# A two-layer transformer block on 8 cores: layer-norm means, variances and rounded maxima in other instructions, and ScalarE's squares of sequence 1 behind the folded weights

## The chip, the cores and the metric

The kernel runs on all 8 cores of one Trainium2 chip. Each core works alone on two of the 16 sequences; no data passes between cores. The metric is the device time in microseconds of the slowest core, as the median of several executions. The cores' engines are PE (TensorE), DVE (VectorE), ACT (ScalarE), POOL (GpSimd) and SP (SyncE, which only issues transfers here).

## What is computed

From the reference, cut to what matters:

```python
x = x + _layernorm(attn(_layernorm(x), W_down, tokeys, toqueries, tovalues, W_unify, b_unify))
x = x + _layernorm(ffn(_layernorm(x), Wqkv, q_scale, k_scale, Wo, ln_g, ln_b, W1, b1, W2, b2))
```

`x` is (16, 256, 128): 16 sequences of 256 tokens with 128 features. `_layernorm` subtracts the mean over the features and divides by sqrt(variance + 1e-5). `attn` is one attention layer of 16 heads of 8 features whose projections act on `x @ W_down`; its softmax is taken over all 256 keys. `ffn` is a stack of 6 layers, each a windowed attention (16 heads of 64, windows of 32 tokens, rotary tables) and a gated feed-forward part.

## The kernel before

A core holds its two sequences as 4 tiles of 128 tokens; sequence `c` has the tiles `2c` and `2c + 1` (`LN_TILES` = 2). Every engine has its own instruction list, written out by hand in one function per engine, and the lists meet in semaphores. So the order on an engine is the order in which the helper functions are called, and a waiting instruction holds up everything behind it on that engine.

The program has three stages.

**The start.** SP issues the loads; ACT issues two more (`w_down`, `parts`). PE first runs three matmuls as a warm-up, then folds the projection weights (`a_fold_weights`, L383 and L385), which needs the loads counted by `in_fold` (`w_down`, `qk_pad`, `v_block`). DVE forms the layer norm of sequence `c` with `ln_centre(c)`, `ln_variance(c)` and `a_scale_x(c)`: a sum over the features (L1443), the mean (L1444), the centred values (L1445), the sum of the squares (L1451), the variance (L1452), and the scaled values (L1461). ACT squares the centred values (`ln_square`, L915), and POOL takes the power -1/2 of the variance (`ln_power`, L1244). Between these POOL clears buffers with MEMSET: `band` (L1263, L1264) before `ln_power(0)`, and half of `k_bd` (L1261, two instructions) after each `ln_power`.

ACT's list at this place is: the squares of sequence 0, the squares of sequence 1, then `a_take_weights` (L921 twice, L924: the folded weights from PSUM to SBUF) and `a_take_x(0)` (L929: the turned tokens of sequence 0). PE turns the tokens (`a_turn_x`, L397) and then projects the first group of heads (`a_project(0)`, L415), which waits for `a_xt_sb` and `a_w_sb`, that is for L929 and L924.

**The slots of the first layer.** Eight items (2 sequences x 4 groups of heads) pass through `a_slot`. For each item PE projects (L415), ACT rounds the upper part (`a_upper_parts`, L937), DVE splits (`a_split`, L1471 and L1472), PE forms scores, DVE takes row maxima (L1488), rounds them (`a_cut_max`, L1499 to L1501), lowers the queries, PE forms the scores again, ACT takes exponentials and PE mixes the values. `a_project(1)` waits for the split of item 0, `a_project(2)` for that of item 1.

**The six layers.** 24 units (layer x sequence x tile) run through a software pipeline, from about 85 us to the end.

The helper `then` makes DVE wait for its own instruction before the next one:

```python
then(red(stat_sum[:, rows], resid[:, rows, :], X, ALU.add))
then(ts(stat_mean[:, rows], stat_sum[:, rows], 1.0 / DIM, None, ALU.mult))
tt(ln_xc[:, rows, :], resid[:, rows, :], wide(stat_mean, rows), ALU.subtract).then_inc(ln_centred, 1)
```

Here `ts` is TENSOR_SCALAR, `tt` TENSOR_TENSOR, `red` TENSOR_REDUCE, and `stt` (below) SCALAR_TENSOR_TENSOR: (in0 op scalar) op in1.

Of the kernel before, what the change touches and what calls it, by code (L numbers as in the profile page):

```python
# [16 lines left out]
P = 128  # L17
# [50 lines left out]
def build(nc, x, w_down, qk_pad, v_block, w_unify, b_unify, w_qkv, w_o, scales, w1, w2, columns,  # L68
# [7 lines left out]
    with ctx:  # L76
        def sb(name, shape, dt=f32):
            return ctx.enter_context(nc.sbuf_tensor(name, shape, dt))

        def sem(name):  # L80
            return ctx.enter_context(nc.semaphore(name))
# [7 lines left out]
        mask_b = sb("mask_b", [P, 2, CHUNK_HEADS, HEAD_DIM], bf16)  # L89
        neg_half = sb("neg_half", [P, 1])  # L90
        stat_sum = sb("stat_sum", [P, SEQS * TILES])
        stat_mean = sb("stat_mean", [P, SEQS * TILES])
        stat_ss = sb("stat_ss", [P, SEQS * TILES])
        stat_var = sb("stat_var", [P, SEQS * TILES])
        stat_rstd = sb("stat_rstd", [P, SEQS * TILES])
# [111 lines left out]
            [sem(f"{name}{i}") for i in range(2)]  # L207
            for name in ("in_q", "in_k", "in_v", "in_o", "in_scales", "in_w1", "in_w2"))
        const_ready, zero_ready, dve_step = sem("const_ready"), sem("zero_ready"), sem("dve_step")
        ln_centred, ln_squared, ln_var = sem("ln_centred"), sem("ln_squared"), sem("ln_var")  # L210
        ln_rstd = sem("ln_rstd")
        stream_ready = sem("stream_ready")
        seq_summed, seq_centred, seq_squared = sem("seq_summed"), sem("seq_centred"), sem("seq_squared")
        seq_ss_done, seq_var_done, seq_rstd_done = sem("seq_ss_done"), sem("seq_var_done"), sem("seq_rstd_done")
# [693 lines left out]
        def _(act):  # L908
            av = nc.scalar.activation

            def ln_square(c):

                act.wait_ge(ln_centred, c + 1)
                rows = slice(c * LN_TILES, (c + 1) * LN_TILES)
                av(ln_sq[:, rows, :], ln_xc[:, rows, :], ACT.Square).then_inc(ln_squared, 1)  # L915
# [81 lines left out]
            act.dma_start(w_down_sb, w_down).then_inc(in_fold, 16)  # L997
            act.dma_start(parts_at[:, :], parts).then_inc(in_first, 16)
            nc.scalar.preload_act_table_set("natural_log_exp_and_others")
            for c in range(SEQS):  # L1000
                ln_square(c)
            a_take_weights()
            a_take_x(0)
            act.wait_ge(in_first, 16 * FIRST_LOADS)
            a_upper_parts(0)
            a_upper_parts(1)
# [228 lines left out]
        def _(pool):  # L1235
# [9 lines left out]

            def ln_power(c):

                pool.wait_ge(ln_var, c + 1)
                rows = slice(c * LN_TILES, (c + 1) * LN_TILES)
                power(stat_rstd[:, rows], stat_var[:, rows], LN_TILES).then_inc(ln_rstd, 1)  # L1250

            def seq_power(n, i):
# [171 lines left out]
        def _(dve):  # L1424
# [10 lines left out]
            def wide(stat, rows):  # L1435

                return stat[:, rows].unsqueeze(2).broadcast_to([P, LN_TILES, DIM])

            def ln_centre(c):
                rows = slice(c * LN_TILES, (c + 1) * LN_TILES)  # L1440

                dve.wait_ge(in_x[c], 16)
                then(red(stat_sum[:, rows], resid[:, rows, :], X, ALU.add))  # L1443
                then(ts(stat_mean[:, rows], stat_sum[:, rows], 1.0 / DIM, None, ALU.mult))  # L1444
                tt(ln_xc[:, rows, :], resid[:, rows, :], wide(stat_mean, rows), ALU.subtract).then_inc(ln_centred, 1)  # L1445

            def ln_variance(c):
                rows = slice(c * LN_TILES, (c + 1) * LN_TILES)

                dve.wait_ge(ln_squared, c + 1)  # L1450
                then(red(stat_ss[:, rows], ln_sq[:, rows, :], X, ALU.add))  # L1451
                ts(stat_var[:, rows], stat_ss[:, rows], 1.0 / DIM, EPS, ALU.mult, ALU.add).then_inc(ln_var, 1)  # L1452

            def a_scale_x(n):

# [36 lines left out]
            def a_cut_max(i):  # L1492


                dve.wait_ge(a_maxed, 2 * i + 2)
                if i >= 2:
                    dve.wait_ge(a_max_ps, i - 1)
                to = a_nmax[:, i % 2, :, :].rearrange("p t (j r) -> p j t r", j=A_PER_GROUP)
                then(nc.vector.tensor_copy(a_max_hi[:, :, :], a_max[:, :, :]))  # L1499
                nc.vector.tensor_copy(to[:, :, :, A_MAX_ROW], a_max_hi[:, :, :].bitcast(f32))  # L1500
                tt(to[:, :, :, A_MAX_ROW + 1], a_max[:, :, :], a_max_hi[:, :, :].bitcast(f32), ALU.subtract)\  # L1501
                    .then_inc(a_cut, 1)

# [545 lines left out]
```

## Time and profile before

| what | value |
|---|---|
| median of 3 executions | 567.81 us (567.07 to 569.75) |
| the profiled execution | 569.96 us |
| its span on the slowest core (core 6) | 567.9 us |
| spans of the 8 cores | 561.5 to 567.9 us |
| busy share of the span on core 6 | PE 85%, DVE 78%, ACT 59%, POOL 58% |
| mean granted TensorE clock, core 0 and core 6 | 0.947 and 0.926 |

A span runs from the first to the last instruction of a core; the profiled execution's own time is 2.06 us longer than the span of its slowest core. The granted clock is the share of 2.4 GHz that TensorE was given: in a short stretch it is 1.00 (2.4 GHz) or 0.50 (1.2 GHz). The rows further down come from the timeline (start and duration in microseconds, engine, line, operation, what it writes and reads, how many are merged, and in brackets the idle time before it with what ended it), from the groups of instructions by line, and from busy time by stretch.

### The profile page before, as it was taken

The numbers are of one execution on the slowest core, as the hardware profiler recorded it, in microseconds if no ns is written. First come the engines' busy times: TensorE is split into PE (matmuls) and PEld (weight loads), VectorE is DVE, ScalarE is ACT, GpSimd is POOL, SyncE is SP. The second block draws the span as 40 slices with busy tenths as digits, with TensorE's granted clock in tenths as the row PEclk, the third lists the DMA queues.
The fourth block names the chain that finished last, engine by engine and source line by source line (L and its number), as shares of the span: only waits on it lengthen the run. The fifth ranks groups of instructions, "written<-read, shape, count | busy, mean of one in ns | idle before, by whom it ended". The sixth has DMA issues, their size and how long they took to land. (4 is left out here: it accounts for less than half of the span.)

```text
span 567.9 us, 12736 instructions; the slowest of 8 cores (561.5 to 567.9 us)
## 1 busy us (share of the span) xinstructions
PE 484.8 (85%) x4636; PEld 333.2 (59%) x4636; DVE 443.0 (78%) x698; ACT 335.0 (59%) x576; POOL 332.0 (58%) x388
## 2 busy tenths in 40 slices
PE   5798775768899999899998999989999899987764
PEld 2555431445666667667666676756767566655653
DVE  6656448888699888988889888988898888986622
ACT  2246333635676677567775678657776577664542
POOL 7200004886667677667766768757777677766111
PEclk9559559889999999999999999999999999998895
DMA  8920000011014203134031240411414101110110
GB/s 176 271 54 1 0 2 0 2 26 30 18 34 115 78 20 96 35 50 137 11 110 33 41 133 20 115 33 30 129 34 116 33 18 23 33 39 2 38 45 6
DMA packets 24860, 31.06 MB, mean 55 GB/s; under 512 B 4704, under 2 KB 15712, under 8 KB 24800
## 3 DMA queue, kind: packets, MB, share of 16 engines
q1 hardware_dynamic: 24512, 30.19, 20.7%
q8 instruction: 38, 0.62, 0.5%
q14 instruction: 22, 0.18, 0.1%
q10 hardware_dynamic: 288, 0.07, 0.1%
HBM read 18.18 MB, written 0.26 MB: 32 GB/s over the span
## 5 line engine op out<-in xcount | busy, mean ns | idle before, releaser
L1311 POOL TENSOR_TENSOR area<-area 128x1024 f32<-128x1024 f32 x48 | 113.6, 2366 | 45.5 <-DVE area L1681 44.1
L601 PE MATMUL quad<-w_qkv_sb,shifted 128*128 128x512 f32 x192 | 91.7, 602 | 2.7 <-ACT v_sb L1071 1.9
L1319 POOL TENSOR_TENSOR area<-area,rnorm 128x1024 f32<-128x1024 f32 x48 | 91.3, 1902 | 3.4
L644 PE MATMUL rest<-ident_f,area 128*128 128x128 f32 x384 | 61.4, 283 | 13.4 <-DVE k_bd L1695 4.5
L644 PEld LDWEIGHTS rest<-ident_f,area 128*128 128x128 f32 x384 | 44.7, 143 | 46.5 <-issue 32.5
L1325 POOL TENSOR_TENSOR area<-area,row_inv 128x1024 f32<-128x1024 f32 x24 | 45.6, 1901 | 35.3 <-DVE row_inv L1726 35.3
L1029 ACT ACTIVATE area<-quad 128x1024 f32<-128x1024 f32 x48 | 49.1, 1023 | 24.8 <-PE quad L601 20.3
L1681 DVE TENSOR_TENSOR area<-quad,table 128x1024 f32<-128x1024 f32 x48 | 58.3, 1215 | 2.3 <-ACT area L1029 2.3
L1651 DVE TENSOR_REDUCE sumsq<-area 128x16 f32<-128x1024 f32 x48 | 57.9, 1213 | 2.8
L1664 DVE TENSOR_TENSOR area<-quad,table 128x1024 f32<-128x1024 f32 x48 | 58.5, 1218 | 1.3 <-issue 0.4
L701 PE MATMUL rest<-band,v_sb 128*64 128x128 f32 x768 | 57.3, 282 | 1.2 <-DMA band<-probs_t 1.1
L724 PEld LDWEIGHTS rest<-att_t,w_o_sb 128*128 128x128 f32 x384 | 46.3, 192 | 13.4 <-issue 12.1
L673 PE MATMUL rest<-k_bd,area 128*32 128x128 f32 x1536 | 53.6, 282 | 0.0
L765 PE MATMUL quad<-ff_xn,w_sb 128*128 128x128 f32 (+1 forms) x288 | 40.7, 295 | 13.8 <-ACT ff_xn L1105 13.8
L1695 DVE COPY k_bd<-rest 64x512 f32<-64x512 f32 x48 | 33.3, 694 | 23.4 <-PE rest L644 23.2
L601 PEld LDWEIGHTS quad<-w_qkv_sb,shifted 128*128 128x128 f32 x192 | 33.6, 195 | 29.1 <-issue 29.1
L616 PE MATMUL quad<-w_qkv_sb,shifted 128*128 128x512 f32 x96 | 46.7, 610 | 4.0 <-DVE area L1664 4.0
L724 PE MATMUL rest<-att_t,w_o_sb 128*128 128x128 f32 x384 | 47.0, 276 | 3.3 <-DVE y_xc L1791 2.1
L1057 ACT ACTIVATE area<-rest 128x512 f32<-128x512 f32 x48 | 28.6, 595 | 31.8 <-PE rest L644 31.7
L673 PEld LDWEIGHTS rest<-k_bd,area 128*32 128x32 f32 x1536 | 40.1, 112 | 11.6 <-issue 11.4
L765 PEld LDWEIGHTS quad<-ff_xn,w_sb 128*128 128x128 f32 (+1 forms) x288 | 35.3, 190 | 18.2 <-ACT ff_xn L1105 13.1
L1244 POOL TENSOR_TENSOR seq_rstd<-seq_var,neg_half 128x2 f32<-128x2 f32 x4 | 2.8, 691 | 73.5 <-DVE seq_var L1555 73.5
(141 smaller groups left out, 921.3 us busy)
## 6 DMA issues: line engine op xcount, KB each, us to landing
band<-probs_t SPq DMA_DIRECT2D x180, 64.0 KB, 2.0
w_qkv_sb<-in_w_qkv SPq DMA_DIRECT2D x18, 512.0 KB, 8.4
w_o_sb<-in_w_o SPq DMA_DIRECT2D x6, 512.0 KB, 4.6
w_sb<-in_w SPq DMA_DIRECT2D x6, 341.0 KB, 4.5
w_sb<-in_w SPq DMA_DIRECT2D x6, 192.0 KB, 4.5
scales_sb<-in_scales SPq DMA_DIRECT2D x6, 128.0 KB, 5.5
area<-in_qk_pad SPq DMA_DIRECT2D x1, 512.0 KB, 5.0
resid<-in_x SPq DMA_DIRECT2D x2, 128.0 KB, 3.9
```

Of the source, the lines that this page charges most:

```text
L601: last = mm(unit_ps[side][:, i * CHUNK:(i + 1) * CHUNK], shifted[:, seq, tile * P:(tile + 1) * P], w_qkv_sb[:, layer % 2, at:at + CHUNK], ...
L644: last = mm(turn_ps[:, i * P:(i + 1) * P], rotated[:, u % 2, side, at:at + P], ident_f[:, :], start=True, stop=True, is_transpose=True)
L673: last = mm(wide_ps[w * WINDOW:(w + 1) * WINDOW, pair * P:(pair + 1) * P], q_t[:, u % 2, pair, w * WINDOW:(w + 1) * WINDOW], k_bd[:, seq, ...
L701: last = mm(wide_ps[rows, pair * P:(pair + 1) * P], v_sb[:, seq, tile, feats], band[:, u % 2, 0:TILE_WINDOWS, probs_of], start=True, stop= ...
L724: last = mm(out_ps[:, :], w_o_sb[:, layer % 2, pair, :], att_t[:, pair, :], start=pair == 0, stop=pair == PAIRS - 1)
L765: last = mm(to[0:rows, k, :], w1_sb[:, layer % 2, first + k * P:first + k * P + rows], ff_xn[:, :], start=True, stop=True)
L1029: av(squares[:, side, :], unit_ps[side], ACT.Square).then_inc(squared[side], 1)
L1311: tt(rotated[:, u % 2, side, :], rotated[:, u % 2, side, :], by_sin[:, side, :], ALU.add)\
L1319: tt(unit, unit, rnorm[:, side, :].unsqueeze(2).broadcast_to([P, HEADS, HEAD_DIM]), ALU.mult)\
L1651: red(sumsq[:, side, :], by_head(squares[:, side, :]), X, ALU.add).then_inc(summed[side], 1)
L1664: tt(by_head(rotated[:, u % 2, side, :]), by_head(unit_ps[side]), table[:, layer % 2, tile, 2 * side, :].unsqueeze(1).broadcast_to([P, HEA ...
L1681: tt(dst, src[:, :, ::-1, :], tab.unsqueeze(1).broadcast_to([P, HEADS, 2, HEAD_DIM // 2]), ALU.mult)\
```

## The change

Four edits:

1. `ln_centre`: the mean is no longer formed by itself. One SCALAR_TENSOR_TENSOR computes `stat_sum * (-1/128) + resid` in place of TENSOR_SCALAR and TENSOR_TENSOR.
2. `ln_variance` and `ln_power`: the variance's TENSOR_SCALAR goes from DVE to POOL, ahead of the power.
3. ACT: `ln_square(1)` is called after `a_take_weights()` and `a_take_x(0)` in place of ahead of them.
4. `a_cut_max`: a CAST and a COPY become two TENSOR_TENSOR that take the maximum of a value with itself.

```diff
-            for c in range(SEQS):
-                ln_square(c)
+            ln_square(0)
             a_take_weights()
             a_take_x(0)
+            ln_square(1)
             act.wait_ge(in_first, 16 * FIRST_LOADS)
...
             def ln_power(c):
 
+                pool.wait_ge(ln_summed, c + 1)
+                rows = slice(c * LN_TILES, (c + 1) * LN_TILES)
+                ts(stat_var[:, rows], stat_ss[:, rows], 1.0 / DIM, EPS, ALU.mult, ALU.add).then_inc(ln_var, 1)
                 pool.wait_ge(ln_var, c + 1)
-                rows = slice(c * LN_TILES, (c + 1) * LN_TILES)
                 power(stat_rstd[:, rows], stat_var[:, rows], LN_TILES).then_inc(ln_rstd, 1)
...
                 then(red(stat_sum[:, rows], resid[:, rows, :], X, ALU.add))
-                then(ts(stat_mean[:, rows], stat_sum[:, rows], 1.0 / DIM, None, ALU.mult))
-                tt(ln_xc[:, rows, :], resid[:, rows, :], wide(stat_mean, rows), ALU.subtract).then_inc(ln_centred, 1)
+                stt(ln_xc[:, rows, :], wide(stat_sum, rows), -1.0 / DIM, resid[:, rows, :], ALU.mult, ALU.add)\
+                    .then_inc(ln_centred, 1)
...
-                then(red(stat_ss[:, rows], ln_sq[:, rows, :], X, ALU.add))
-                ts(stat_var[:, rows], stat_ss[:, rows], 1.0 / DIM, EPS, ALU.mult, ALU.add).then_inc(ln_var, 1)
+                red(stat_ss[:, rows], ln_sq[:, rows, :], X, ALU.add).then_inc(ln_summed, 1)
...
-                then(nc.vector.tensor_copy(a_max_hi[:, :, :], a_max[:, :, :]))
-                nc.vector.tensor_copy(to[:, :, :, A_MAX_ROW], a_max_hi[:, :, :].bitcast(f32))
+                then(tt(a_max_hi[:, :, :], a_max[:, :, :], a_max[:, :, :], ALU.max))
+                upper = a_max_hi[:, :, :].bitcast(f32)
+                tt(to[:, :, :, A_MAX_ROW], upper, upper, ALU.max)
```

The order on ACT at the start, before (L915 squares, L921 and L924 the folded weights, L929 the turned tokens, L937 the upper parts):

```order
L999 ACT_TABLE_LOAD
L915 ACTIVATE ln_sq<-ln_xc 128x256 x2
L921 ACTIVATE area<-rest 128x512 x2
L924 ACTIVATE area<-rest 128x128
L929 ACTIVATE area<-rest 128x256
L937 ACTIVATE area<-rest,parts_at 128x512 x3
```

and in the changed kernel (the lines stand one lower there):

```order
L998 ACT_TABLE_LOAD
L914 ACTIVATE ln_sq<-ln_xc 128x256
L920 ACTIVATE area<-rest 128x512 x2
L923 ACTIVATE area<-rest 128x128
L928 ACTIVATE area<-rest 128x256
L914 ACTIVATE ln_sq<-ln_xc 128x256
L936 ACTIVATE area<-rest,parts_at 128x512 x3
```

The second square has moved from in front of the three reads of the weights to behind the read of the turned tokens.

The order on DVE in the same place, before (from the first sum over the features to the first split):

```order
L1443 TENSOR_REDUCE stat_sum<-resid 128x2
L1444 TENSOR_SCALAR stat_mean<-stat_sum 128x2
L1445 TENSOR_TENSOR ln_xc<-resid,stat_mean 128x256
L1451 TENSOR_REDUCE stat_ss<-ln_sq 128x2
L1452 TENSOR_SCALAR stat_var<-stat_ss 128x2
L1461 TENSOR_TENSOR area<-ln_xc,stat_rstd 128x256
L1443 TENSOR_REDUCE stat_sum<-resid 128x2
L1444 TENSOR_SCALAR stat_mean<-stat_sum 128x2
L1445 TENSOR_TENSOR ln_xc<-resid,stat_mean 128x256
L1451 TENSOR_REDUCE stat_ss<-ln_sq 128x2
L1452 TENSOR_SCALAR stat_var<-stat_ss 128x2
L1461 TENSOR_TENSOR area<-ln_xc,stat_rstd 128x256
```

and in the changed kernel:

```order
L1444 TENSOR_REDUCE stat_sum<-resid 128x2
L1445 SCALAR_TENSOR_TENSOR ln_xc<-stat_sum,resid 128x256
L1452 TENSOR_REDUCE stat_ss<-ln_sq 128x2
L1461 TENSOR_TENSOR area<-ln_xc,stat_rstd 128x256
L1444 TENSOR_REDUCE stat_sum<-resid 128x2
L1445 SCALAR_TENSOR_TENSOR ln_xc<-stat_sum,resid 128x256
L1452 TENSOR_REDUCE stat_ss<-ln_sq 128x2
L1461 TENSOR_TENSOR area<-ln_xc,stat_rstd 128x256
L1471 SCALAR_TENSOR_TENSOR a_qk<-area,parts_at,rest 128x256
```

Four TENSOR_SCALAR are gone from DVE; nothing has changed its place. The scaled values of sequence 1 (the second L1461) still stand ahead of the first split (L1471).

On POOL the start now reads (`ln_power` is L1249 and L1243 there):

```order
L1265 MEMSET band 128x2560
L1249 ISA
L1249 TENSOR_SCALAR stat_var<-stat_ss 128x2
L1243 TENSOR_TENSOR stat_rstd<-stat_var,neg_half 128x2
L1262 MEMSET k_bd 128x8x288 x2
L1249 TENSOR_SCALAR stat_var<-stat_ss 128x2
L1243 TENSOR_TENSOR stat_rstd<-stat_var,neg_half 128x2
L1262 MEMSET k_bd 128x8x288 x2
```

The two TENSOR_SCALAR of the variances are new; the MEMSETs keep their places.

## Rows read from the trace of the kernel before

**Rows 1.** Spans and mean granted TensorE clock of three of the eight cores

```profile
core 0: 561.5 us, clock 0.947
...
core 4: 563.5 us, clock 0.938
...
core 6: 567.9 us, clock 0.926
```

**Rows 2.** Timeline of PE on core 6 at the start

```profile
6.87 1.98 PE L383 MATMUL rest<-area 128*128 128x512 f32 x4
...
9.96 0.41 PE L397 MATMUL rest<-ident_f,area 128*128 128x128 f32 x2 [0.88 <-DMA ident_f<-in_ident]
13.99 2.08 PE L415 MATMUL rest<-area 128*128 128x256 f32 x4 [3.63 <-ACT area L929]
```

**Rows 3.** Timeline of ACT on core 6 at the start

```profile
12.12 0.42 ACT L915 ACTIVATE ln_sq<-ln_xc 128x256 f32<-128x256 f32 x1 [5.87 <-DVE ln_xc L1445]
12.44 1.06 ACT L921 ACTIVATE area<-rest 128x512 f32<-128x512 f32 x2
...
13.55 0.40 ACT L929 ACTIVATE area<-rest 128x256 f32<-128x256 f32 x1
16.17 0.69 ACT L937 ACTIVATE area<-rest,parts_at 128x512 fp32r<-128x512 f32 x1 [2.23 <-PE rest L415]
```

**Rows 4.** Timeline of DVE on core 6 at the start

```profile
4.00 1.33 DVE L1444 TENSOR_SCALAR stat_mean<-stat_sum 128x2 f32<-128x2 f32 x1
...
6.73 0.17 DVE L1452 TENSOR_SCALAR stat_var<-stat_ss 128x2 f32<-128x2 f32 x1
7.79 0.42 DVE L1461 TENSOR_TENSOR area<-ln_xc,stat_rstd 128x256 f32<-128x256 f32 x1 [0.89 <-POOL stat_rstd L1244]
...
8.57 3.05 DVE L1444 TENSOR_SCALAR stat_mean<-stat_sum 128x2 f32<-128x2 f32 x1
...
14.05 0.42 DVE L1461 TENSOR_TENSOR area<-ln_xc,stat_rstd 128x256 f32<-128x256 f32 x1 [0.87 <-POOL stat_rstd L1244]
16.96 0.48 DVE L1471 SCALAR_TENSOR_TENSOR a_qk<-area,parts_at,rest 128x256 fp32r<-128x256 f32 x1 [2.48 <-ACT area L937]
```

**Rows 5.** Timeline of POOL on core 6 at the start

```profile
3.08 2.23 POOL L1264 MEMSET band<- 128x2560 f32 x1
...
7.63 3.97 POOL L1261 MEMSET k_bd<- 128x2304 f32 x2
```

**Rows 6.** Busy time by stretch, cores 0 and 6 (PEclk: the granted clock)

```profile
core 0: us, PE busy (x) PEld busy (x) DVE busy (x) ACT busy (x) POOL busy (x), PEclk, DMA share, GB/s
10.00:100.00 90.00, 64.49 (x376) 35.39 (x376) 60.81 (x119) 37.76 (x63) 19.38 (x23) 0.77 0.22 61
...
core 6: us, PE busy (x) PEld busy (x) DVE busy (x) ACT busy (x) POOL busy (x), PEclk, DMA share, GB/s
10.00:100.00 90.00, 67.53 (x368) 37.08 (x368) 56.89 (x115) 34.79 (x55) 14.37 (x15) 0.68 0.22 61
```

**Rows 7.** Timeline of PE on core 4 at the start

```profile
12.71 0.38 PE L397 MATMUL rest<-ident_f,area 128*128 128x128 f32 x2
14.00 1.13 PE L415 MATMUL rest<-area 128*128 128x256 f32 x4 [0.91 <-ACT area L929]
```

**Rows 8.** Timeline of DVE on core 6, the update of `resid` for sequences 0 and 1

```profile
72.82 0.61 DVE L1563 SCALAR_TENSOR_TENSOR resid<-area,seq_rstd,resid 128x128 f32<-128x128 f32 x2 [0.48 <-POOL seq_rstd L1244]
...
90.71 2.41 DVE L1563 SCALAR_TENSOR_TENSOR resid<-area,seq_rstd,resid 128x128 f32<-128x128 f32 x2
```

**Rows 9.** Timeline of POOL on core 6 beside the second of these

```profile
90.36 2.34 POOL L1311 TENSOR_TENSOR area<-area 128x1024 f32<-128x1024 f32 x1
```

**Rows 10.** Groups by line on core 6 (out<-in xcount, busy us, mean ns of one)

```profile
L1333 POOL TENSOR_SCALAR ff_var<-ff_mean_var 128x1 f32<-128x1 f32 x24 | 5.3, 222 | 11.5 <-DVE ff_mean_var L1754 9.9
...
L1499 DVE CAST a_max_hi<-a_max 128x8 fp32r<-128x8 f32 x8 | 1.4, 170 | 0.3
...
L1501 DVE TENSOR_TENSOR a_nmax<-a_max,a_max_hi 128x8 f32<-128x8 f32 x8 | 1.3, 165 | 0.0
```

More of the change, by code:

```diff
@@ L91, in build @@
         stat_sum = sb("stat_sum", [P, SEQS * TILES])
-        stat_mean = sb("stat_mean", [P, SEQS * TILES])
         stat_ss = sb("stat_ss", [P, SEQS * TILES])
@@ L209, in build @@
         const_ready, zero_ready, dve_step = sem("const_ready"), sem("zero_ready"), sem("dve_step")
-        ln_centred, ln_squared, ln_var = sem("ln_centred"), sem("ln_squared"), sem("ln_var")
-        ln_rstd = sem("ln_rstd")
+        ln_centred, ln_squared, ln_summed = sem("ln_centred"), sem("ln_squared"), sem("ln_summed")
+        ln_var, ln_rstd = sem("ln_var"), sem("ln_rstd")
         stream_ready = sem("stream_ready")
```

## The prediction

> **What bounds the kernel now.** Begin with the cores, since the time is that of the slowest. Eight copies of one program end between 561.5 and 567.9 us [rows 1]. Busy time by stretch tells where they part: from 10 to 100 us core 0 had a mean granted clock of 0.77, core 6 one of 0.68 [rows 6]. Clock 1.00 is 2.4 GHz and 0.50 is 1.2 GHz, so core 6 spent (0.77 - 0.68) x 90 / 0.5 = 16.2 us more at 1.2 GHz, and ended 6.4 us later. That makes about 0.4 us for each microsecond more at the low clock, a rate that I use below. It also shows that what is lost before 100 us is still missing at the end: nothing later waits for anything but this chain, so a gain at the start should be kept as well.
>
> Next the timelines of the start, engine by engine, on core 6. PE turns the first tokens until 10.37 us and then has nothing to do for 3.63 us until L415, the first projection, starts at 13.99; what ended the wait was ACT's L929 [rows 2]. L929 takes 0.40 us and comes last in an unbroken run on ACT: square of sequence 1 at 12.12, folded weights from 12.44, turned tokens at 13.55 [rows 3]. Before this run ACT was idle for 5.87 us, waiting for DVE's centred values of sequence 1. So PE's first projection for sequence 0 waits for the statistics of sequence 1, only because the square stands first in ACT's list.
>
> Why are these statistics late? DVE's mean (L1444) works on 2 numbers per partition and takes 1.33 and 3.05 us, while the variance (L1452), the same operation on the same shape, takes 0.17 [rows 4]. Compare their ends with POOL: the first mean ends at 5.33 and the MEMSET of `band` at 5.31; the second ends at 11.62 and the MEMSETs of `k_bd` at 11.60 [rows 4, 5]. A TENSOR_SCALAR of DVE that meets a MEMSET of POOL is held to its end. The two stalls are 1.33 - 0.17 = 1.16 and 3.05 - 0.17 = 2.88 us.
>
> **The change, part by part, on core 6.**
>
> *The square behind the tokens.* ACT no longer needs the second centred values before L929. The weights come from matmuls of which the last two rows' work, L383, ended at 8.85 [rows 2], and their reads take 13.55 - 12.44 = 1.11 us [rows 3]; with the small L385 behind L383 they fit before 10.47. L929 then waits for L397 alone, which ends at 10.37. From PE to ACT a hand-over takes 16.17 - 16.07 = 0.10, from ACT to PE 13.99 - 13.95 = 0.04 [rows 2, 3]. So L415 starts at 10.37 + 0.10 + 0.40 + 0.04 = 10.91 in place of 13.99: **3.08 us earlier**. The cover of the weights is the wait for the identity matrix, which held L397 for 0.88 us; were it gone, the reads would be next in line, and they are done by then too.
>
> *What is late next: the statistics of sequence 1 on DVE.* The moved square runs at 10.87. In the old run it was 14.05 - 12.12 = 1.93 us from the start of this square to the scaled values (second L1461) [rows 3, 4]. In the new one a TENSOR_SCALAR of POOL, 0.22 [rows 10], replaces DVE's 0.17, with one hand-over more, 0.04 to 0.10: 2.0 to 2.1. L1461 runs from 12.9 to 13.3 and stands ahead of the first split, L1471. With L415 at its old 2.08, L937 starts at 10.91 + 2.08 + 0.10 = 13.09 and L1471 0.79 later, at 13.88 (16.17 to 16.96 before [rows 3, 4]). So the queue on DVE is clear 0.6 us ahead, and the 3.08 us are whole. If L415 ran at the 1.13 us that core 4 shows [rows 7], L1471 could start at 12.93 but would wait for L1461 until 13.3: 3.66 us earlier than 16.96. These are the bounds, **3.08 and 3.66**. I take 3.08, since the later slots ran at either clock and the extra 0.58 may well be paid back there.
>
> *Sum and fused centring.* TENSOR_SCALAR and TENSOR_TENSOR become one SCALAR_TENSOR_TENSOR with two inputs in SBUF. Is that one held as well? The nearest row by operation says yes: two of them took 0.61 us alone and 2.41 beside a TENSOR_TENSOR of POOL that ran from 90.36 to 92.70 [rows 8, 9]. The nearest by its neighbour says no: L1461, two inputs in SBUF, took 0.42 us at 7.79, inside the MEMSETs of 7.63 to 11.60 [rows 4, 5]. What POOL does decides, so I take 0.42 and no stall. The other end is a stall as long as now; then the second L1461 stays at 14.05 to 14.47, L1471 follows at 14.50, and 16.96 - 14.50 = 2.46 us are gained.
>
> By the Trainium skill, SBUF — State Buffer, Who interferes with whom, a VectorE instruction with two SBUF inputs contends with a GpSimd instruction that reads SBUF and not with one that only writes it. By that, the trace agrees in both rows, and the sum is 3.08; by the row of the same operation alone it would be 2.46.
>
> *The variance on POOL.* It adds 0.22 to POOL twice. The first time nobody waits: `a_x` is needed by L397, which waits for a load until 9.96 [rows 2]. The second is counted above. The MEMSETs behind it start earlier than now.
>
> *The rounded maxima.* CAST 0.170 against TENSOR_TENSOR 0.165, the COPY likewise [rows 10], eight times two: under 0.1 us either way. No MEMSET runs there, so no stall goes.
>
> *The sum*: -3.08. The profiled execution took 569.96 us, 2.15 above the median, so its own time would become 566.9. On the median, 567.81 - 3.08 = **564.7 us**, 0.54% less. About 0.5%, 2.84 us, is what a measurement of this kernel can tell from no change: the forecast stands just beyond it.
>
> **The rivals.**
>
> *The clock takes it back.* The gain of the start is whole, but the slowest core's slots are met by the clock in another phase, and 1 to 7.5 us more of them run at 1.2 GHz: 0.4 to 3.0 us given back, 565.1 to 567.7 us. For it: cores 4 and 6 both began L415 at 14.0 and ended 4.4 us apart [rows 1, 2, 7]. Against it: core 6 already had by far the lowest clock.
>
> *A late load becomes the bound.* On core 4 the same L397 ends only at 13.09, and L415 waited 0.91 us [rows 7]. There the change gives 14.00 - (13.09 + 0.54) = 0.37 us. Such a core as the slowest one gives 567.4. Against it: core 4 ended at 563.5 [rows 1], 4.4 us ahead of core 6. The old stall hid this load on every core.
>
> *The clock holds.* With 0.5 us of idle time before L415 in place of 3.63, PE may stay at 2.4 GHz for the first slots. Core 4, with 0.91 us idle, ran L415 in 1.13 us, core 6 in 2.08 [rows 2, 7]. That gives 3.66 at the first split, and if the 0.95 us come again in the next projection 4.6: 563.2 to 564.2. Against it: L1471 waits for L1461 then, which idles PE again. The Trainium skill, TensorE: Matmul & The Clock Gate, Part 1, says that the clock follows how busy the array has been recently; rows 2 and 7 agree, and it would make this case of the forecast.
>
> *Slower.* One mechanism: the clock. If in the slots the slowest core never gets back to 2.4 GHz, each microsecond costs 0.4; to be slower by 2.84 it must lose 3.08 + 2.84 = 5.9 us, 14.8 us more at 1.2 GHz, a mean clock of 0.60 where core 6 had 0.68: 570.7 us. Nothing in the edits asks for it.
>
> *The change doesn't do what it says*: the new instruction is held behind the MEMSETs, 2.46 us, 565.3 us.
>
> **How the numbers follow.** Forecast 0.36 (563.9 to 565.1), the clock takes it back 0.25, the clock holds 0.17, a late load 0.12, slower 0.06, held 0.04. Faster by over 0.5% means under 564.97: nearly all of the forecast, 0.33, and the clock that holds, 0.17, make 0.50. Within 0.5%: 0.03 + 0.25 + 0.12 + 0.04 = 0.44. Slower: 0.06. The range reaches from 562.0 (the clock holds, on every core) to 567.7 (all but the whole gain returned); outside are the slower case and the ends of two others, some 0.13.
>
> **What the changed profile would show.** Right: the new L1445 at about 0.42 us twice beside MEMSETs; ACT's L928 at 10.5 on core 6, ahead of the second square; L414 at 10.9; L1471 at 13.3 to 13.9; on a core with a late load L414 hardly moved. Wrong: L1445 as long as the MEMSETs; L1471 held by L1461 past 14; L414 early but the eighth rounding of maxima not some 3 us earlier on the slowest core, which would be the clock's doing and show as a mean clock from 10 to 100 us below 0.68.

## The result and the profile after

The changed kernel takes **565.15 us** (median of 20 runs, 561.64 to 569.82); the kernel before, run beside it, 569.65 (20 runs, 566.91 to 570.09). The ratio is 0.9931, 95% interval 0.9912 to 0.995: faster by 0.69%. The 3 runs that the forecast was set on had a median of 567.81, low in the spread of the later 20; so the forecast's 564.7 and the measured 565.15 lie nearer to each other than the gains do, 3.08 us (0.54%) against 0.69%. Of the kernels below whose waits are filled with extra matmuls, 9 of the 17 runs had two or more cores of a die at a lower clock, which is rare in the other kernels; 7 of the 9 are left out of the ratios, which hold for the remaining runs alone.

The cores of the profiled execution (565.38 us), where [rows 1] had 561.5 to 567.9 us:

```profile
core 0: 558.6 us, clock 0.953
...
core 2: 563.5 us, clock 0.932
core 3: 560.2 us, clock 0.947
...
core 6: 556.7 us, clock 0.949
```

Core 6, the slowest before, is now the fastest, and core 2 is the slowest. The start on core 6, first PE, which answers to [rows 2] (start us, us, engine, line, operation, tiles, and in brackets the idle time before it and what ended it):

```profile
6.13 1.98 PE L382 MATMUL rest<-area 128*128 128x512 f32 x4
...
8.17 0.38 PE L396 MATMUL rest<-ident_f,area 128*128 128x128 f32 x2
9.25 1.13 PE L414 MATMUL rest<-area 128*128 128x256 f32 x4 [0.69 <-ACT area L928]
```

The first projection (L414, L415 before) waits 0.69 us behind the turned tokens, in place of 3.63, and takes 1.13 us in place of 2.08: TensorE is still at 2.4 GHz. The tokens are turned by 8.55 us, not 10.37, since the loads came sooner in this execution. ACT, beside [rows 3]:

```profile
8.64 0.27 ACT L923 ACTIVATE area<-rest 128x128 f32<-128x128 f32 x1
8.80 0.39 ACT L928 ACTIVATE area<-rest 128x256 f32<-128x256 f32 x1
9.06 0.43 ACT L914 ACTIVATE ln_sq<-ln_xc 128x256 f32<-128x256 f32 x1
10.48 0.69 ACT L936 ACTIVATE area<-rest,parts_at 128x512 fp32r<-128x512 f32 x1 [0.99 <-PE rest L414]
```

The turned tokens (L928) now stand ahead of the square of sequence 1 (L914). But L928 starts 0.25 us behind the end of L396, where a hand-over was put at 0.10: ACT is still at the last folded weight, L923. DVE, beside [rows 4]:

```profile
4.07 0.42 DVE L1445 SCALAR_TENSOR_TENSOR ln_xc<-stat_sum,resid 128x256 f32<-128x256 f32 x1
...
7.53 0.43 DVE L1445 SCALAR_TENSOR_TENSOR ln_xc<-stat_sum,resid 128x256 f32<-128x256 f32 x1
9.52 0.42 DVE L1452 TENSOR_REDUCE stat_ss<-ln_sq 128x2 f32<-128x256 f32 x1 [1.57 <-ACT ln_sq L914]
11.43 0.43 DVE L1461 TENSOR_TENSOR area<-ln_xc,stat_rstd 128x256 f32<-128x256 f32 x1 [1.48 <-POOL stat_rstd L1243]
11.77 0.47 DVE L1471 SCALAR_TENSOR_TENSOR a_qk<-area,parts_at,rest 128x256 fp32r<-128x256 f32 x1
```

and POOL, beside [rows 5]:

```profile
6.41 3.98 POOL L1262 MEMSET k_bd<- 128x2304 f32 x2
10.36 0.19 POOL L1249 TENSOR_SCALAR stat_var<-stat_ss 128x2 f32<-128x2 f32 x1
10.63 0.70 POOL L1243 TENSOR_TENSOR stat_rstd<-stat_var,neg_half 128x2 f32<-128x2 f32 x1
```

The second L1445 runs from 7.53 to 7.96, in the middle of the clears of `k_bd`, and takes 0.43 us; where the mean stood there it took 3.05. The sum of squares ends at 9.94, and POOL's variance waits for the clears until 10.36. The first split, L1471, has no idle time ahead of it: it starts when L1461 ends, while the upper parts (L936) were there at 11.17. It starts 5.19 us earlier than in [rows 4].

That is more than the chain gives, because the loads of an execution come when they come. Core 3 shows the other side. PE, and then DVE:

```profile
12.37 0.48 PE L396 MATMUL rest<-ident_f,area 128*128 128x128 f32 x2
13.32 1.13 PE L414 MATMUL rest<-area 128*128 128x256 f32 x4 [0.47 <-ACT area L928]
```

```profile
15.19 0.43 DVE L1461 TENSOR_TENSOR area<-ln_xc,stat_rstd 128x256 f32<-128x256 f32 x1 [1.16 <-POOL stat_rstd L1243]
15.53 0.47 DVE L1471 SCALAR_TENSOR_TENSOR a_qk<-area,parts_at,rest 128x256 fp32r<-128x256 f32 x1
```

Here the folded weights came late, and L414 starts only 0.7 us earlier than the 14.0 us that all eight cores had before.

To take the loads out, the next table counts in stretches. Each number is the mean over the eight cores of a profiled execution, from the timelines of the cores: the end of the first turned tokens (it hangs on the loads), from there to the start of the first split (the chain), from there to the start of the eighth rounding of maxima (the slots), and from there to the end of the span (the rest). The kernels of the experiments below stand in it too.

| kernel | turned | chain | slots | rest | span |
|---|---|---|---|---|---|
| before | 10.71 | 6.00 | 47.25 | 499.8 | 563.7 |
| **the change** | 9.86 | 2.98 | 46.31 | 500.2 | 559.3 |
| order alone | 10.68 | 4.00 | 47.00 | 499.9 | 561.6 |
| statistics alone | 10.77 | 3.18 | 46.50 | 499.6 | 560.1 |
| clears later | 10.80 | 3.17 | 48.40 | 499.8 | 562.1 |
| array busy | 10.25 | 5.81 | 46.58 | 499.7 | 562.3 |
| maxima back | 10.07 | 2.93 | 47.77 | 500.0 | 560.8 |
| variance back | 9.62 | 2.93 | 47.37 | 499.6 | 559.6 |
| clear that reads | 12.00 | 9.31 | 47.24 | 499.9 | 568.4 |
| split first | 10.59 | 2.72 | 46.68 | 499.8 | 559.7 |
| start filled | 9.92 | 2.93 | 42.93 | 499.8 | 555.6 |
| array filled | 10.19 | 2.89 | 42.92 | 497.1 | 553.1 |
| filled, split first | 10.27 | 2.67 | 42.16 | 496.8 | 551.9 |

Of the mean span's 4.4 us, the chain gives 3.0, the loads of this execution 0.85, the slots 0.9, and the rest takes 0.4 back. Without one execution's luck: the turned tokens of the twelve kernels other than "clear that reads" end at 10.3 us on average, and 10.3 + 2.98 = 13.3 for the first split is 3.4 us before the 16.7 of the stalled chain (16.0 to 17.0 on the eight cores). The slots' 0.9 is not shown to belong to the change: in the five kernels with the change's start, the clears in their place and no extra matmuls (the change, statistics alone, maxima back, variance back, split first) they take from 46.31 to 47.77, on average 46.93 against 47.25 before. Over all cores of the compared runs the mean span is 559.9 us (20 runs) against 564.2 for the kernel before (41 runs of all comparisons), 4.3 less; of the 0.9 us beyond the start's 3.4 the slots may thus give some 0.3, and the rest is open.

### The profile page after: what moved, and what is told of

Same layout as the page of the kernel before. It is cut to its first block and busy times, and to the rows that moved or that the text cites. A ratio compares the mean times of both kernels' runs of the same rounds, so it can differ in the third digit from the quotient of the medians.

```text
span 563.5 us, 12734 instructions; the slowest of 8 cores (556.7 to 563.5 us)
## 1 busy us (share of the span) xinstructions
PE 481.7 (85%) x4636; PEld 332.6 (59%) x4636; DVE 438.5 (78%) x694; ACT 335.4 (60%) x576; POOL 332.9 (59%) x390
## 5 line engine op out<-in xcount | busy, mean ns | idle before, releaser
L600 PE MATMUL quad<-w_qkv_sb,shifted 128*128 128x512 f32 x192 | 93.8, 613 | 2.7 <-ACT v_sb L1070 1.9
L723 PEld LDWEIGHTS rest<-att_t,w_o_sb 128*128 128x128 f32 x384 | 46.3, 192 | 13.5 <-issue 12.1
L764 PE MATMUL quad<-ff_xn,w_sb 128*128 128x128 f32 (+1 forms) x288 | 42.0, 301 | 13.9 <-ACT ff_xn L1104 13.9
L615 PE MATMUL quad<-w_qkv_sb,shifted 128*128 128x512 f32 x96 | 46.5, 608 | 4.0 <-DVE area L1665 4.0
L764 PEld LDWEIGHTS quad<-ff_xn,w_sb 128*128 128x128 f32 (+1 forms) x288 | 36.5, 195 | 18.4 <-ACT ff_xn L1104 13.3
L700 PEld LDWEIGHTS rest<-band,v_sb 128*64 128x64 f32 x768 | 42.4, 137 | 5.3 <-issue 3.5
```

Of the source, the lines that this page charges most:

```text
L600: last = mm(unit_ps[side][:, i * CHUNK:(i + 1) * CHUNK], shifted[:, seq, tile * P:(tile + 1) * P], w_qkv_sb[:, layer % 2, at:at + CHUNK], ...
L700: last = mm(wide_ps[rows, pair * P:(pair + 1) * P], v_sb[:, seq, tile, feats], band[:, u % 2, 0:TILE_WINDOWS, probs_of], start=True, stop= ...
L723: last = mm(out_ps[:, :], w_o_sb[:, layer % 2, pair, :], att_t[:, pair, :], start=pair == 0, stop=pair == PAIRS - 1)
L764: last = mm(to[0:rows, k, :], w1_sb[:, layer % 2, first + k * P:first + k * P + rows], ff_xn[:, :], start=True, stop=True)
```

## The experiments

**Order alone: the kernel before with ACT's new order and nothing else.**

```diff
-            for c in range(SEQS):
-                ln_square(c)
+            ln_square(0)
             a_take_weights()
             a_take_x(0)
+            ln_square(1)
```

> The kernel before with ScalarE's square of sequence 1 behind the folded weights and the turned tokens, and nothing else. Theory (the start's chain): L415 starts 0.54 us after L397 ends, as in the changed kernel; the second mean (L1444) still ends with the MEMSETs of k_bd at about 11.6 us, so the second L1461 stays at 14.05 and the first split follows at 14.5 in place of 16.0 to 17.0: 1.5 to 2.5 us less, some 0.4%, less than the whole change. Rival (the order is worth nothing as long as the statistics are late): no change, first split at 16 or later. Rival (the clock): as much as the whole change, since PE's idle stretch is gone here too.

Measured: 566.63 us, ratio 0.9949 (0.9933 to 0.9965). PE and DVE on core 6:

```profile
10.55 1.13 PE L415 MATMUL rest<-area 128*128 128x256 f32 x4 [0.69 <-ACT area L929]
```

```profile
8.57 3.05 DVE L1444 TENSOR_SCALAR stat_mean<-stat_sum 128x2 f32<-128x2 f32 x1
...
14.06 0.43 DVE L1461 TENSOR_TENSOR area<-ln_xc,stat_rstd 128x256 f32<-128x256 f32 x1 [0.87 <-POOL stat_rstd L1244]
14.40 0.47 DVE L1471 SCALAR_TENSOR_TENSOR a_qk<-area,parts_at,rest 128x256 fp32r<-128x256 f32 x1
```

The projection is early, 3.44 us before [rows 2], and the split gains 2.56: the stalled mean still sets L1461 at 14.06, which stands ahead of L1471 on DVE. The wait that was taken from PE turns up on DVE. Of the chain's 3.0 us the order alone gives 2.0. The projection followed the turned tokens by 0.69 us on six cores, where 0.54 had been expected.

**Statistics alone: the changed kernel with the old order on ACT.**

```diff
-            ln_square(0)
+            for c in range(SEQS):
+                ln_square(c)
             a_take_weights()
             a_take_x(0)
-            ln_square(1)
```

> The changed kernel with ScalarE's order as before (square of sequence 1 ahead of the folded weights). Theory: the centred values of sequence 1 are there at about 8.2 to 9.5 us, before or beside the folded weights, so the square costs ScalarE 0.4 us that it has; L415 at most 0.5 us later than in the changed kernel on a core whose second x load is late, the first split at 11.6 to 13.5: the same as the changed kernel within 0.2%. Rival (the order is what gains): L415 stays near 14 and little is gained.

Measured: 565.61 us, ratio 0.9942 (0.9922 to 0.9961), the chain at 3.18. With the mean not held, the square of sequence 1 comes early enough to stand ahead of the tokens at little cost on average. On a core with a late second load it is more than was expected: on core 5 the projection waited 2.09 us in place of 0.69, and the first splits came at 12.3 to 16.4 us, not 11.6 to 13.5. So the two halves of the change, 2.0 and 2.8 us of the chain by themselves, make 3.0 together: they remove the same wait, one at its cause and one at its effect.

**Clears later: the kernel before, with POOL's clears behind both powers.**

```diff
             nc.gpsimd.memset(band[:, 0, 1:, :], 0.0).then_inc(zero_ready, 1)
-            nc.gpsimd.memset(band[:, 1, :, :], 0.0).then_inc(zero_ready, 1)
             ln_power(0)
+            ln_power(1)
+            nc.gpsimd.memset(band[:, 1, :, :], 0.0).then_inc(zero_ready, 1)
             zero_keys(0, 0)
             zero_keys(0, 1)
-            ln_power(1)
```

> The kernel before, every VectorE instruction as it was, with GpSimd's clears of band's second half and of k_bd moved behind both powers. Theory (a TENSOR_SCALAR is held to the end of a MEMSET that runs beside it): both L1444 take about 0.17 us, the centred values of sequence 1 are there at 7.7 to 9.5, and the time is that of the changed kernel within 0.3%. Rival (these TENSOR_SCALAR are slow for a reason of their own): L1444 still takes over 1 us and nothing is gained.

Measured: 566.15 us, ratio 0.9955 (0.9935 to 0.9975). The two means on core 6:

```profile
4.92 0.17 DVE L1444 TENSOR_SCALAR stat_mean<-stat_sum 128x2 f32<-128x2 f32 x1
...
9.11 0.17 DVE L1444 TENSOR_SCALAR stat_mean<-stat_sum 128x2 f32<-128x2 f32 x1
```

All sixteen means of the eight cores take 0.17 us. The instruction is the same as in [rows 4]; only what POOL does beside it is gone. So the hold by the MEMSETs is shown, and the chain falls to 3.17 without a new instruction on DVE. But the time fell less than the change's: over all cores of its seven runs the mean span is 562.1 us, 2.2 more than the change's. Part of this stands in the first slot. DVE and POOL on core 0:

```profile
19.22 1.15 DVE L1499 CAST a_max_hi<-a_max 128x8 fp32r<-128x8 f32 x1
...
12.45 7.90 POOL L1261 MEMSET k_bd<- 128x2304 f32 x4
```

The CAST of the first rounded maxima, 0.17 us in every other kernel that has it, now meets the clears that were moved and ends 0.02 us behind them; on the eight cores it takes 0.43 to 1.68 us, 1.0 more on average. So the hold was moved rather than removed. The clock differs too: from 10 to 100 us its mean over the cores was 0.76, the change's 0.79; whether the CAST sets this off was not tried.

**Array busy: the kernel before, with two more matmuls of zeros behind the turned tokens.**

```diff
             a_turn_x(0)
+            for i in range(2):
+                mm(quad[:, 0:CHUNK], band[:, 0, 0, 0:P], band[:, 0, 0, :], start=True, stop=True)
             a_project(0)
```

> The kernel before with two more matmuls of 128x512 (the warm-up's, into a bank that is not read) between L397 and L415, so that PE is busy for 1.8 us of the 3.6 that it waited; on a core with a late load they push L415 back by up to 0.6 us. Theory (the chain, not the clock, is the gain): first split at 16.0 to 17.0 as before, the time within 0.5% of before. Rival (the shorter idle stretch keeps the clock up, and that is the gain): over half of the changed kernel's 0.7% is gained with the start where it was.

Measured: 568.23 us, ratio 0.9975 (0.9959 to 0.9991). PE and DVE on core 6:

```profile
10.43 1.88 PE L574 MATMUL quad<-band 128*128 128x512 f32 x4
14.00 1.13 PE L415 MATMUL rest<-area 128*128 128x256 f32 x4 [1.69 <-ACT area L931]
```

```profile
16.03 0.48 DVE L1473 SCALAR_TENSOR_TENSOR a_qk<-area,parts_at,rest 128x256 fp32r<-128x256 f32 x1 [1.54 <-ACT area L939]
```

The projection starts at 14.00 as before and takes 1.13 us, so the split comes 0.93 us earlier, and the time falls by a quarter of a per cent, with an interval from 0.09 to 0.41%. This is what a projection at 2.4 GHz is worth by itself: by the ratios about a third of the change's gain, though the interval allows an eighth to over a half. The forecast left it out.

**Maxima back: the changed kernel with CAST and COPY in the rounded maxima.**

```diff
-                then(tt(a_max_hi[:, :, :], a_max[:, :, :], a_max[:, :, :], ALU.max))
-                upper = a_max_hi[:, :, :].bitcast(f32)
-                tt(to[:, :, :, A_MAX_ROW], upper, upper, ALU.max)
+                then(nc.vector.tensor_copy(a_max_hi[:, :, :], a_max[:, :, :]))
+                nc.vector.tensor_copy(to[:, :, :, A_MAX_ROW], a_max_hi[:, :, :].bitcast(f32))
```

> The changed kernel with the rounded maxima formed by CAST and COPY again. Theory (the maxima are worth nothing, as 0.170 against 0.165 us an instruction): each rounding and its copy take 0.17 us as before, the first split comes where the changed kernel has it (11.7 to 13.2 us on most cores), and the time is that of the changed kernel, 565.2, 0.993 of the kernel before, within 0.3%. Rival (CAST or COPY is held by something in the slots, and the slots gained from its going): the eighth rounding some 1 us later than 57 to 60.5, and the ratio at 0.996 or more.

Measured: 564.96 us, ratio 0.992 (0.99 to 0.9939). No difference to the change that could be measured. In the profiled execution the eighth rounding came at 60.8 us on average against 59.2, as the rival had it, but each CAST still took 0.17 us, and the time does not show it. The last clear of `k_bd` ends some 2.9 us ahead of the first rounding here, so the CAST meets none.

**Variance back: the changed kernel with the variance on DVE again.**

```diff
-                red(stat_ss[:, rows], ln_sq[:, rows, :], X, ALU.add).then_inc(ln_summed, 1)
+                then(red(stat_ss[:, rows], ln_sq[:, rows, :], X, ALU.add))
+                ts(stat_var[:, rows], stat_ss[:, rows], 1.0 / DIM, EPS, ALU.mult, ALU.add).then_inc(ln_var, 1)
...
-                pool.wait_ge(ln_summed, c + 1)
-                ts(stat_var[:, rows], stat_ss[:, rows], 1.0 / DIM, EPS, ALU.mult, ALU.add).then_inc(ln_var, 1)
                 pool.wait_ge(ln_var, c + 1)
```

> The changed kernel with the variance on DVE again, and POOL's power waiting for it. Theory (the TENSOR_SCALAR of DVE is held by a MEMSET of POOL only while one runs: the first variance meets none, since POOL's clears of k_bd stand behind the power that waits for it, and the second meets the end of the clears on the cores that are early): the first variance takes 0.17 us on every core, the second 0.17 where the sum of squares ends behind the clears, and on the others it lasts to their end; nowhere is the first split more than 0.3 us from the changed kernel's, and the time is within 0.3% of 565.2, 0.990 to 0.995 of the kernel before. Rival (the variance was held for long and its move to POOL carries part of the gain): a second variance of over 1 us on several cores, splits later by as much, and 0.996 or more.

Measured: 563.97 us, ratio 0.9905 (0.9877 to 0.9933), and the chain at 2.93. DVE on core 2, and POOL there:

```profile
5.06 0.28 DVE L1451 TENSOR_SCALAR stat_var<-stat_ss 128x2 f32<-128x2 f32 x1
...
10.35 0.17 DVE L1451 TENSOR_SCALAR stat_var<-stat_ss 128x2 f32<-128x2 f32 x1
```

```profile
3.08 2.24 POOL L1263 MEMSET band<- 128x2560 f32 x1
5.42 0.70 POOL L1243 TENSOR_TENSOR stat_rstd<-stat_var,neg_half 128x2 f32<-128x2 f32 x1
```

One detail of the expectation missed: with a mean that no longer waits, the first variance of two cores comes well before 5.32, meets the MEMSET of `band`, and is held to its end, 0.28 us and on core 4 0.31. The second is 0.17 on all cores. The variance's move to POOL thus gains nothing here.

**Clear that reads: the changed kernel, `k_bd` cleared by a TENSOR_TENSOR.**

```diff
-                nc.gpsimd.memset(k_bd[:, seq, :, side, :], 0.0).then_inc(zero_ready, 1)
+                at = k_bd[:, seq, :, side, :]
+                none = band[:, 0, 0, 0:1].unsqueeze(1).broadcast_to([P, PAIRS, WINDOW + TOKENS])
+                tt(at, none, none, ALU.add).then_inc(zero_ready, 1)
```

> The changed kernel, but POOL clears k_bd by adding two zeros that it reads from SBUF (TENSOR_TENSOR) where a MEMSET only wrote. Theory (a DVE instruction with two inputs in SBUF is held by a POOL instruction that reads SBUF, and not by one that only writes): the centring of sequence 1, 0.42 us beside the MEMSETs, now lasts to the end of a clear, over 1.5 us, and the first split comes 1.5 us or more later than 11.7 to 13.2, while the first projection stays at 0.69 after the turned tokens. The clear itself takes 2 us or more. Rival (the forms of DVE that are held are told apart by the operation alone: SCALAR_TENSOR_TENSOR is not held by POOL's clears of any kind): the centring stays at 0.42 and the splits where they were. In time the theory gives back what a late split costs, up to 0.3%: 565 to 567; the durations decide.

Measured: 575.33 us, ratio 1.0103 (1.0076 to 1.013). DVE on core 0, and POOL:

```profile
6.53 4.17 DVE L1463 TENSOR_TENSOR area<-ln_xc,stat_rstd 128x256 f32<-128x256 f32 x1 [1.17 <-POOL stat_rstd L1243]
10.62 0.41 DVE L1446 TENSOR_REDUCE stat_sum<-resid 128x2 f32<-128x256 f32 x1
11.06 3.80 DVE L1447 SCALAR_TENSOR_TENSOR ln_xc<-stat_sum,resid 128x256 f32<-128x256 f32 x1
...
16.92 4.18 DVE L1463 TENSOR_TENSOR area<-ln_xc,stat_rstd 128x256 f32<-128x256 f32 x1 [1.16 <-POOL stat_rstd L1243]
21.03 0.47 DVE L1473 SCALAR_TENSOR_TENSOR a_qk<-area,parts_at,rest 128x256 fp32r<-128x256 f32 x1
```

```profile
6.39 8.19 POOL L1264 TENSOR_TENSOR k_bd<-band 128x2304 f32<-128x2304 f32 x2
...
16.80 8.19 POOL L1264 TENSOR_TENSOR k_bd<-band 128x2304 f32<-128x2304 f32 x2
```

The centring (L1447 here) goes from 0.42 to 3.80 us on every core. The scaled values (L1463), two inputs in SBUF as well, go from 0.42 to 4.17, about one clear's length (half of 8.19). The sum, one input, stays at 0.41, and the split, whose second input is PSUM, at 0.47 between the clears of 16.8 to 25 us. So the reader holds what the writer lets pass, and the operation's name does not decide. The time missed the expectation by some 9 us, because it counted the centring alone and not the scaled values twice.

**Split first: the changed kernel with the first split ahead of the scaled values of sequence 1.**

```diff
-            a_scale_x(1)
             dve.wait_ge(in_first, 16 * FIRST_LOADS)
             a_split(0)
+            a_scale_x(1)
```

> The changed kernel with the first split on DVE ahead of the scaled values of sequence 1. Theory (on seven cores of eight the first split waits 0.2 to 0.4 us for the scaled values, and later for nothing more): the split starts with the end of ACT's upper parts on every core, 0.2 to 0.5 us earlier than in the changed kernel, more on a core whose second load is late, and the time is 0 to 0.2% less, 564 to 565.2. Rival (the 3 us of the start still leave the chain somewhere behind): no difference in the split, or a split that comes earlier and a time over 565.5.

Measured: 564.63 us, ratio 0.9914 (0.9893 to 0.9935). The split now follows ACT's upper parts on every core, and the chain falls from 2.98 to 2.72. In time no difference to the change can be told.

**Array filled: matmuls of zeros in TensorE's waits.** In the changed kernel, 128x512 ahead of the second and the third projection, 128x256 ahead of the first turned maxima, and 128x256 ahead of the first keys of slots 1 and 6 to 8, into a part of PSUM that holds nothing then:

```diff
             a_project_v(0, (a_xt_sb, 1))
+            fill(CHUNK)
             a_project(1)
...
+                if i == 1 or 6 <= i <= A_ITEMS:
+                    pe.wait_ge(a_exped, 2 * i - 2)
+                    fill(TOKENS)
                 if 1 <= i <= A_ITEMS:
                     a_keys(i - 1, 0)
```

where `fill(width)` is one matmul of the cleared `band` into `rest[:, 0:width]`.

> The changed kernel with matmuls of zeros in TensorE's waits: 128x512 ahead of the second projection and of the third, 128x256 ahead of the first turned maxima, and 128x256 ahead of the first keys of slots 1 and 6 to 8. Theory (what the slots lose from 15 to 35 and from 50 to 75 us is the clock's fall to 0.50 after idle stretches, at 0.4 us per us): the mean granted clock from 10 to 100 us rises from 0.79 to 0.87 or more, the projections of slots 1 and 2 take 1.13 us in place of 2.07, and the time falls by 3 to 6 us, to 559 to 562, 0.983 to 0.988 of the kernel before. Rival (the clock falls all the same, or falls later for it): the mean clock at 0.80 or less, the extra matmuls stand in the way of the chain with 0.5 to 1 us each where the wait was shorter, and the time is 565 to 568.

Measured: ratio 0.985 (0.9763 to 0.9937) from five runs of 558.26 to 570.90 us; the profiled execution took 558.26 us, its mean span is 553.1 and its slots 42.92 us against 46.31. On cores 0 and 6 the clock fell all the same, and their slots took 47.6 and 46.1 us.

**Start filled: those of the first two slots alone.**

```diff
-                if i == 1 or 6 <= i <= A_ITEMS:
+                if i == 1:
```

> The changed kernel with the matmuls of zeros of the first two slots alone, none in slots 6 to 8. Theory (the fall of the clock near 15 to 23 us is what costs most of the start, and is answered by these four matmuls): the projections of slots 1 to 3 at 1.13 us on most cores, a low stretch from 45 to 60 us as in the changed kernel, and half to three quarters of the 7 us that all the fills gained: 560 to 562, 0.983 to 0.987 of the kernel before. Rival (the fills of slots 6 to 8 carry the gain): 563 to 565.

Measured: six runs from 560.15 to 580.20 us, and no ratio. The profiled execution took 560.15 us. Its slots, 42.93 us, are as short as with all fills, and its rest, 499.8, is that of the kernels without any: what the fills of slots 6 to 8 give comes behind the eighth rounding.

**Filled, split first: all fills, those of slots 6 to 8 now 128x512, and the split first.**

```diff
-                    fill(TOKENS)
+                    fill(TOKENS if i == 1 else CHUNK)
...
-            a_scale_x(1)
             dve.wait_ge(in_first, 16 * FIRST_LOADS)
             a_split(0)
+            a_scale_x(1)
```

> The changed kernel with both additions: the first split ahead of the scaled values of sequence 1, and matmuls of zeros in TensorE's waits, those of slots 6 to 8 now 128x512, as 1.0 us of wait stayed there behind the 128x256 ones. Theory (the clock): two or more cores of eight still fall to 0.50 near 22 us, the others hold 1.00 until 55 us or later; spans of 549 to 556 us, 556 to 559 in time, 0.977 to 0.982 of the kernel before. Rival (the longer matmuls stand in the way of the keys, 0.3 to 0.5 us in each of three slots): 559 to 561.

Measured: 558.33 us, ratio 0.9834 (0.9789 to 0.9879): 1.7% faster than the kernel before. Its interval ends below that of the change. The three kernels by stretch on core 1 (us, busy time and count of each engine, then the granted clock, DMA share and GB/s), first the change:

```profile
10.00:45.00 35.00, 28.30 (x188) 17.07 (x190) 23.47 (x50) 14.36 (x19) 5.41 (x7) 0.71 0.52 154
45.00:75.00 30.00, 22.23 (x166) 12.86 (x159) 16.82 (x44) 13.43 (x23) 1.38 (x2) 0.68 0.01 1
```

then the start filled:

```profile
10.00:45.00 35.00, 28.26 (x229) 16.64 (x227) 26.95 (x60) 17.39 (x23) 5.74 (x7) 1.00 0.59 167
45.00:75.00 30.00, 23.70 (x129) 12.54 (x130) 14.14 (x37) 11.53 (x21) 1.38 (x2) 0.54 0.00 1
```

then all filled, split first:

```profile
10.00:45.00 35.00, 28.77 (x231) 17.33 (x232) 26.98 (x60) 18.09 (x26) 5.93 (x7) 1.00 0.56 167
45.00:75.00 30.00, 20.01 (x142) 9.61 (x141) 20.61 (x44) 13.84 (x23) 4.38 (x4) 1.00 0.00 1
```

On this core the fills of the start hold 2.4 GHz from 10 to 45 us; without those of slots 6 to 8 the clock then falls, to 0.54, and with them it stays at 1.00. The expectation had two or more cores falling near 22 us, and a ratio of 0.977 to 0.982; one core fell, core 4:

```profile
20.07 0.60 PE L575 MATMUL rest<-band 128*128 128x256 f32 x2
21.20 0.50 PE L466 MATMUL rest<-a_qk 32*128 32x256 f32 x4 [0.53 <-DVE a_qk L1519]
21.63 2.07 PE L414 MATMUL rest<-area 128*128 128x256 f32 x4
```

Core 1 ran the same rows up to there, with the same waits, and its L414 took 1.13 us at 22.05; why the clock fell on core 4 and not on core 1 is open. It is the slowest core of that execution, 555.4 us against 549.6 to 553.5.

## Why the prediction was right or wrong

**What bounds the start: right.** The mean was held by the MEMSETs (clears later: 0.17 on all cores), and the square ahead of the tokens kept PE waiting.

**The fused centring not held: right,** on all cores, 0.42 to 0.43 us. The forecast chose between two rows of the old trace by what POOL does, and the clear that reads shows that this decides: 0.42 beside a MEMSET, 3.80 beside a TENSOR_TENSOR. By the Trainium skill, SBUF — State Buffer, Who interferes with whom, a VectorE instruction with two SBUF inputs contends with a GpSimd instruction that reads SBUF and not with one that only writes, and one with at most one SBUF input, outside the two-port modes, with neither; 3.80 and 4.17 beside the reader against 0.42 and 0.43 for the same two beside the writer, and 0.41 for the sum, agree. The same section of the Trainium skill counts TENSOR_SCALAR among the operations that can take both ports and so contend; 3.05 against 0.17 for the mean agrees.

**The square behind the tokens, 10.37 + 0.10 + 0.40 + 0.04: mis-sized by 0.15.** The wait from the turned tokens to the projection was 0.69 to 0.70 us on seven cores, not 0.54. The step that failed is "the reads would be next in line, and they are done by then too": L923, the read of the third weight, ends at 8.91 on core 6, 0.36 us behind the turned tokens.

**3.08 taken of the bounds 3.08 and 3.66: the wrong end.** L414 ran at 2.4 GHz, 1.13 us, on all eight cores. On core 6 the chain from the turned tokens to the split fell from 6.59 to 3.22 us, by 3.37: inside the bounds. The clock's share was left out on the ground that the later slots may pay it back; the slots of the five kernels named above show no such loss, 46.93 us on average against 47.25, and array busy measured what the clock alone is worth, 0.25% (0.09 to 0.41).

**"The queue on DVE is clear 0.6 us ahead": wrong with it.** At the faster projection the split waited for L1461 on seven cores of eight. The other bound had foreseen this wait; split first measured it, 0.26 us of the chain, with nothing to be told in the time. On core 6 it was longer than the 2.0 to 2.1 us from the moved square to the scaled values: 11.43 - 9.06 = 2.37, as POOL's variance, counted at 0.22, began 0.42 us behind the sum of squares, at the end of the clears.

**The whole gain put on the square's move: wrong in its attribution.** Order alone gives 2.0 us of the chain, statistics alone 2.8, both 3.0. Either half would have had most of it. The price of the rival in which the new instruction is held, 2.46 us on core 6, is what order alone gives there, 2.56.

**A late load: real, not decisive.** On core 3 L414 started at 13.32, as the rival had it, but that core was not the last. The loads matter more than the forecast saw: the stalled chain had brought all cores to 14.0 us, early loads too, and without it the early cores gain more than 3.08. That core 6 had turned its tokens by 8.55 us and not by 10.37 hangs on the loads of that execution, and is luck.

**"Nothing later waits for anything but this chain": right on average, wrong on the slowest core.** The rest took 499.8 us before and 500.2 after. On core 2 it took 503.6. Two stretches of core 0 and then of core 2 (columns as above):

```profile
100.00:116.00 16.00, 10.52 (x128) 6.78 (x127) 13.63 (x15) 7.28 (x15) 13.45 (x19) 0.91 0.04 10
440.00:456.00 16.00, 13.53 (x150) 9.73 (x149) 14.03 (x22) 11.96 (x21) 12.26 (x15) 1.00 0.07 17
```

```profile
100.00:116.00 16.00, 11.50 (x94) 6.24 (x92) 12.34 (x15) 7.47 (x16) 12.47 (x22) 0.79 0.01 2
440.00:456.00 16.00, 14.00 (x136) 10.38 (x137) 12.89 (x22) 9.66 (x18) 9.26 (x13) 0.79 0.13 30
```

Core 2 was at 1.2 GHz for (0.91 - 0.79) x 16 / 0.5 + (1.00 - 0.79) x 16 / 0.5 = 10.6 us more, and its rest was 503.65 - 499.66 = 4.0 us longer than core 0's. By these rows such falls decide which core is slowest, and so the time; that they cause the 4.0 us, and what sets them off, was not tried.

**0.4 us per us at 1.2 GHz: not one rate.** From 10 to 100 us the mean clock of the eight cores was 0.75 before and 0.95 with all filled, split first: (0.95 - 0.75) x 90 / 0.5 = 36 us less at 1.2 GHz. Beyond what came by the first split (16.70 - 12.94 = 3.8) the mean span fell by 8.0 us, 0.2 us per us, with the time of the extra matmuls in it. Core 2 above lost 4.0 us for 10.6, near 0.4 again. Which rate holds where is open; the forecast used its 0.4 only to price the rivals.

**The maxima at nothing, the variance at nothing: right,** with the clears where they are. The first CAST comes some 2.9 us behind the last clear in maxima back; in clears later, where it does not, it is held for up to 1.68 us.

In all, the forecast was right in the sign and in the wait that goes, and close in the amount, 0.54% against 0.69%. The amount is right in part by luck: its sum, 3.08 us, lacked the clock and the loads and was too large by the 0.15 us of L923, and the slowest core is now another one, core 2, late by 4.0 us that the forecast had no term for.

## What to carry to other kernels

A tiny instruction that takes microseconds has a neighbour: compare its end with the ends of what the other engines run beside it, and move either one; then look at what the moved one meets in its new place, as the CAST of clears later did. When two edits remove the same wait, try each alone before a gain is put down to one of them. And when an engine's clock falls in waits that cannot be removed, idle work in them may pay: here the ratio went from 0.993 to 0.983 with it and the split's place, though core 4 lost its clock all the same.

## What was not expected of the hardware

One TENSOR_SCALAR on 2 numbers a partition was held over two MEMSETs back to back, not let in between them: 3.05 us, its end 0.02 us behind the second [rows 4, 5]. Matmuls of zeros held the clock on most cores: on core 1, with them the granted clock from 45 to 75 us was 1.00, without them 0.54 to 0.68. By the Trainium skill, TensorE: Matmul & The Clock Gate, Part 1, the gate follows how busy the array has been; the stretches of core 1 agree, and core 4 of the same execution, which fell with the same work and waits behind it, does not follow from the rows here.
